# First sequence of an attention and sign-weight FFN kernel: output-weight loads four chunks later, x columns ahead of the sign stores, weight sums spread over the chunks, query splits first

## The diff under test

In the sync queue, the four loads of W_out stand in chunks 12 to 15 of the loop instead of 8 to 11. After the loop, the spread of the row scales and the x columns of the next sequence stand ahead of most sign stores; the rest of the stores follow the load of `res`. On VectorE, the sums and differences of the weight quarters are single operations over chunks 2 to 7 and 10 to 13 instead of groups of four in chunks 2, 3, 10 and 11; the weight rests follow in pairs (chunks 9, 10, 14, 15), and ScalarE's high parts move with them. After the chunks, the query rests 0 and 1 are made after two and four residual rows. TensorE's wait for all four row sums ahead of the seven products becomes three waits, each ahead of the product that reads them.

```diff
             for c in range(RING, H):
                 up_raw(c)
-                if c >= 2 * RING and c < 3 * RING:
-                    late_piece(K + (c - 2 * RING))
+                if c >= KEEP:
+                    late_piece(K + (c - KEEP))
...
                     store_scales()
+                    spread_scales()
                     for c in range(RING, 2 * RING):
                         keep_down(c)
-                    spread_scales()
-                    for c in range(2 * RING, KEEP):
-                        keep_down(c)
-                    for c in range(KEEP, H):
-                        keep_up(c)
                     sp.wait_ge(up_signed, H)
                     for k in range(K):
                         if k:
                             sp.wait_ge(down_signed, KEEP + k + 1)
                         sp.dma_start(xz[:, k, :], x_cols[1, k]).then_inc(x1_in[k], 16)
-                        keep_down(KEEP + k)
+                        if k:
+                            keep_down(2 * RING + k - 1)
                     sp.wait_ge(wout_set, K)
                     sp.dma_start(res[:], x[b].rearrange("(r p) d -> p r d", p=P)).then_inc(res_in, 16)
+                    keep_down(KEEP - 1)
+                    for c in range(KEEP, H):
+                        keep_up(c)
+                    for c in range(KEEP, H):
+                        keep_down(c)
...
-                    if first and 4 <= c < 8:
-                        weights_hi(0, c - 4)
-                    if first and c >= 12:
-                        weights_hi(1, c - 12)
+                    if first and 5 <= c < 9:
+                        weights_hi(0, c - 5)
+                    if first and 13 <= c < 15:
+                        weights_hi(1, 2 * (c - 13))
+                        weights_hi(1, 2 * (c - 13) + 1)
...
                     if first and c == 2:
-                        weight_parts(base, 0)
+                        weight_part(0, 0)
                     if first and c == 3:
-                        weight_quarters(base, 0)
-                    if first and 5 <= c < 9:
-                        weights_lo(0, c - 5)
+                        weight_part(0, 1)
+                        weight_part(0, 2)
+                    if first and c == 4:
+                        weight_part(0, 3)
+                        weight_quarter(base, 0, 0)
+                    if first and 5 <= c < 8:
+                        weight_quarter(base, 0, c - 4)
+                    if first and 9 <= c < 11:
+                        weights_lo(0, 2 * (c - 9))
+                        weights_lo(0, 2 * (c - 9) + 1)
                     if first and c == 10:
-                        weight_parts(base, 1)
+                        weight_part(1, 0)
                     if first and c == 11:
-                        weight_quarters(base, 1)
-                    if first and c >= 13:
-                        weights_lo(1, c - 13)
+                        weight_part(1, 1)
+                        weight_part(1, 2)
+                        weight_part(1, 3)
+                    if first and 12 <= c < 14:
+                        weight_quarter(base, 1, 2 * (c - 12))
+                        weight_quarter(base, 1, 2 * (c - 12) + 1)
+                    if first and 14 <= c:
+                        weights_lo(1, 2 * (c - 14))
+                        weights_lo(1, 2 * (c - 14) + 1)
...
                 if first:
-                    weights_lo(1, 3)
-                    for r in range(R):
-                        residual(base, b, r)
+                    residual(base, b, 0)
+                    residual(base, b, 1)
+                    query_lo(b, 0)
+                    residual(base, b, 2)
+                    residual(base, b, 3)
+                    query_lo(b, 1)
                 landed(base, count[0])
                 ffn_scaled(b, 0)
                 ffn_scaled(b, 1)
                 ffn_added(b, 0)
                 ffn_added(b, 1)
-                query_lo(b, 0)
-                if first:
-                    query_lo(b, 1)
-                    query_lo(b, 2)
+                query_lo(b, 2 if first else 0)
...
-                pe.wait_ge(sz_set, b * 4)
                 product(x0, quarter(0, 0, 0), K_TOP, True)
                 product(z, quarter(0, 1, 0), K_LOW, True)
+                pe.wait_ge(sz_set, b * 4 - 3)
                 product(w, summed_quarter(S1, 0), T1, True)
```

More of the change, by code:

```diff
@@ L864, in products, with weight_part @@
                                         kvb[:, slot, 1, :], ALU.mult).then_inc(prod_set, 1)
-            def weight_parts(base, half):
+            def weight_part(half, i):
                 if half:
@@ L871, in weight_parts, with weight_quarter @@
                     dve.wait_ge(acc_set, 1)
[L872 to L876, removed]
+                slot = (K_TOP, V_TOP, V_LOW, K_LOW)[i]
+                step(nc.vector.tensor_tensor(sums[i], win_hi[:, slot, half, :].bitcast(F32),
+                                             win_lo[:, slot, half, :].bitcast(F32), ALU.add))
+            def weight_quarter(base, half, i):
                 landed(base, count[0])
[L879 to L884, removed]
+                if i >= 2:
+                    dve.wait_ge(t_set, half * 4 + i)
+                out, less = ((0, 0), (1, 1), (2, 0), (3, 2))[i]
+                whole = (1, 2, 2, 3)[i]
+                nc.vector.tensor_tensor(sums[out], sums[whole], sums[less], ALU.subtract).then_inc(t_set, 1)
             def weights_lo(half, i):
@@ L1204, in keys_values_7 @@
                 pe.wait_ge(zt_set, b * K + K)
-                pe.wait_ge(sz_set, b * 4)
                 product(x0, quarter(0, 0, 0), K_TOP, True)
                 product(z, quarter(0, 1, 0), K_LOW, True)
+                pe.wait_ge(sz_set, b * 4 - 3)
                 product(w, summed_quarter(S1, 0), T1, True)
                 pe.wait_ge(kv_biased, kv_done(b, D1A))
+                pe.wait_ge(sz_set, b * 4 - 1)
                 product(x0, summed_quarter(S2, 0), T2, False)
@@ L1212, in keys_values_7 @@
                 pe.wait_ge(kv_biased, kv_done(b, D3A))
+                pe.wait_ge(sz_set, b * 4)
                 product(w, summed_quarter(S4, 0), V_LOW, False)
```

## What the kernel has to compute

```python
xn = layernorm(x)                              # (8, 512, 512)
# attention part
Xn = layernorm(xn) * gamma + beta
Q, K, V = split(Xn @ W_in + b_in, 3)           # W_in 512 x 1536
K, V = rotary(K, 256), rotary(V, 256)
A = 0.5 * sum_rows(K / |K| * V / |V|) + 0.5
attn = (A * Q) @ W_out + b_out + xn
# FFN part, weights reduced to their signs
hidden = relu(einsum('bsd,hd->bsh', xn, sign(up)) * up_scale)      # 2048 hidden
ffn = einsum('bsh,dh->bsd', hidden, sign(down)) * down_scale * output_scale
out = x + attn + ffn
```

## Where the time went without the edit

| what | value |
|---|---|
| median of 3 runs | 849.9 us |
| profiled execution: its own time / its span | 849.68 us / 847.9 us |
| TensorE matmul (PE) busy | 818.7 us, 97% |
| VectorE (DVE) busy | 587.8 us, 69% |
| ScalarE (ACT) busy | 318.2 us, 38% |
| GpSimd (POOL) busy | 157.7 us, 19% |
| chain of work that ended last | PE 87%, DVE 7%, DMA 2%, POOL 2% |

### Its profile

How to read it: one execution, slowest core, us unless ns; L and a number is a source line. 1 busy time by engine, 2 the same in 40 slices (tenths; PEclk the granted TensorE clock), 3 DMA queues, 4 the chain that set the end, 5 groups by cost and what they waited for, 6 DMA issues and landing times.

```text
span 847.9 us, 11650 instructions
## 1 busy us (share of the span) xinstructions
PE 818.7 (97%) x3598; PEld 670.3 (79%) x3598; DVE 587.8 (69%) x1084; ACT 318.2 (38%) x599; POOL 157.7 (19%) x170
## 2 busy tenths in 40 slices
PE   6996978999999999999999999999999999999998
PEld 4874856888888888888888888888888888888886
DVE  7884498866859568685677658685786947867323
ACT  3545623333324335153243433343342433414322
POOL 5377020310204002130012102030021300222000
PEclk9997999999999999999999999999999999999999
DMA  7538861365342551435613554226524265124511
GB/s 276 174 112 309 295 226 50 114 185 173 101 143 65 187 165 58 148 107 178 173 49 113 183 162 123 90 95 187 172 74 148 78 190 167 57 79 125 137 38 49
DMA packets 64438, 117.85 MB, mean 139 GB/s; under 512 B 8096, under 2 KB 8224, under 8 KB 64416
## 3 DMA queue, kind: packets, MB, share of 16 engines
q1 hardware_dynamic: 64416, 117.58, 44.0%
HBM read 100.74 MB, written 16.81 MB: 139 GB/s over the span
## 4 chain that ended last, share of the span: by engine, by line
PE 87%; DVE 7%; DMA 2%; POOL 2%; issue 1%; SPq 1%; ACT 1%; ACTq 0%; DVEq 0%; POOLq 0%
PE bank L1258 13%; PE bank L1244 13%; PE bank L1259 13%; PE bank L1245 13%; PE bank L1129 7%; PE bank L1131 7%; PE bank L1130 7%; PE bank L1186 5%; PE bank L1188 5%; PE bank L1187 5%; DVE win_lo L797 1%; PE bank L1266 1%; DMA xz<-in_x_cols 1%; DMA xz<-in_down 1%; POOL bout_bc L476 1%
## 5 line engine op out<-in xcount | busy, mean ns | idle before, releaser
L1244 PE MATMUL bank<-zt_hi,up_ring 128*128 128x512 f32 x512 | 200.4, 391 | 0.0
L1245 PE MATMUL bank<-zt_lo,up_ring 128*128 128x512 f32 x512 | 199.5, 390 | 0.0
L1258 PE MATMUL bank<-down_ring,hid_hi 128*128 128x512 f32 x480 | 188.1, 392 | 5.4 <-DVE hid_lo L945 5.3
L1259 PE MATMUL bank<-down_ring,hid_lo 128*128 128x512 f32 x480 | 187.6, 391 | 0.0
L945 DVE TENSOR_TENSOR hid_lo<-full,hid_hi 128x512 fp32r<-128x512 f32 x128 | 96.1, 756 | 131.1 <-ACT hid_hi L623 131.1
L622 ACT ACTIVATE full<-bank,uscale_c 128x512 f32<-128x512 f32 x128 | 88.1, 688 | 236.0 <-PE bank L1245 229.5
L1244 PEld LDWEIGHTS bank<-zt_hi,up_ring 128*128 128x128 f32 x512 | 96.4, 188 | 19.9
L1245 PEld LDWEIGHTS bank<-zt_lo,up_ring 128*128 128x128 f32 x512 | 96.3, 188 | 19.9
L1258 PEld LDWEIGHTS bank<-down_ring,hid_hi 128*128 128x128 f32 x480 | 90.5, 189 | 26.7 <-DVE hid_lo L945 7.7
L1259 PEld LDWEIGHTS bank<-down_ring,hid_lo 128*128 128x128 f32 x480 | 90.6, 189 | 18.6
L609 ACT ACTIVATE junk<-kvb 128x512 bf16<-128x512 f32 x64 | 40.4, 631 | 161.3 <-DVE kvb L819 156.0
(11 more groups left out here) (166 smaller groups left out, 1344.2 us busy)
## 6 DMA issues: line engine op xcount, KB each, us to landing
up_ring<-sign_store SPq DMA_DIRECT2D x112, 256.0 KB, 2.6
down_ring<-sign_store SPq DMA_DIRECT2D x112, 256.0 KB, 2.6
res<-in_x SPq DMA_DIRECT2D x8, 1024.0 KB, 7.2
out<-res SPq DMA_DIRECT2D x32, 256.0 KB, 2.0
xz<-in_x_cols SPq DMA_DIRECT2D x6, 1024.0 KB, 5.3
xz<-in_up SPq DMA_DIRECT2D x16, 256.0 KB, 3.8
xz<-in_down SPq DMA_DIRECT2D x16, 256.0 KB, 4.0
sign_store<-up_ring SPq DMA_DIRECT2D x16, 256.0 KB, 4.3
```

The source lines that it names most:

```text
L1244: mm(bank[:], sign[:, k, :], zt_hi[:, k, :], start=(k == 0), stop=False)
L1245: last = mm(bank[:], sign[:, k, :], zt_lo[:, k, :], start=False, stop=(k == K - 1))
L1258: mm(banks[r][:], hid_hi[:, c % HID_SLOTS, s], sign, start=(c == 0), stop=False)
L1259: last = mm(banks[r][:], hid_lo[:, c % HID_SLOTS, s], sign, start=False, stop=(c == H - 1))
```

## On the chip

Run time went down by 1.8%.

The changed kernel takes 834.74 us (median of 4 runs, 834.38 to 835.50) against 849.77 us for the kernel before beside it: 15.0 us less, ratio 0.9823 with a 95% interval of 0.9806 to 0.9840. The profiled execution took 834.38 us with a span of 832.6 us. The forecast was 833.4 us, between 829 and 840 us.

What follows compares the result with a forecast made beforehand. TensorE, busy for 97% of the span, was taken as the bound. Its first-sequence terms, 1.76 + 8.03 + 4.23 + 3 + 1 - 1.5 = 16.5 us, taken from 849.9 us gave 833.4 us, 8 times in 10 between 829 and 840 us.

Steps and rivals of the forecast that it cites:

- The queue's stall, 8.03 us: First sequence, down product of chunk 5: raw down weights queue behind the first output-weight load; this 8.03 us wait should vanish.
- the 3 us for low clock: First sequence, after the waits: some 17 matmuls at about 0.2 us more, over both clock dips, 3 us to gain.
- The wait of 1.76 us for the weight sums: Down product of chunk 4: VectorE's sums and differences, spread over six chunks, fit between the halves; 1.76 us gained.
- 1.5 us for the crowded last chunks: Chunks 12 to 15: each carries one VectorE operation more, so 1.5 us of the gain comes back.
- The late wait of 4.23 us: Down product of a late chunk: x columns some 3 to 5 us earlier cover most of the wait; 4.23 us counted.
- The query order, 1 us: Output product: two queries split before the residuals finish, the third still follows four FFN operations; 1 us of 2.72 us counted.
- Slower by VectorE's crowded last chunks: Raw weights still stall, last chunks stop TensorE 4 us in each of four, clock low: some 852 us; slower 0.03.
- No gain in the later sequences: Sequences after the first: nothing gained, as TensorE hardly waits in them.

## Looking back

### Why the prediction was right in its sum, and where its reasons were off

The forecast was 16.5 us faster; measured were 15.0 us. The main cause of the outcome: the x columns of the second sequence are used by VectorE 15.53 us earlier (at 91.70 against 107.23 us), and from there to the last rest of the query VectorE is the bound. That stretch took 30.60 us before the change and 30.80 us after it. Two thirds of the gain come from the sync queue no longer standing before the first W_out load: with the four loads alone moved in the kernel before, the columns are used 10.98 us earlier and the kernel takes 9.8 us less.

The chain of waits of the changed kernel shows this path in order of time (start, length, what). Between the last two pieces shown it stays on VectorE, but for gaps in which VectorE waits for no other engine:

```profile
86.62 5.06 DMA xz<-in_x_cols
91.70 1.17 DVE xz L782
...
123.24 0.50 PE bank L1144
```

What holds the column load until 86.62 us is the sync queue itself. The last sign of the up weights, which the load waits for, begins on ScalarE at 80.97 us and takes 0.63 us. The queue stands from 79.79 to 83.76 us for the round trip of the row scales and then issues four sign stores:

```profile
79.36 0.43 SPq L377 DMA_DIRECT2D row_scales<-nxt  x1
83.76 0.33 SPq L381 DMA_DIRECT2D kvb<-row_scales  x1
84.14 2.44 SPq L319 DMA_DIRECT2D sign_store<-sz_hi  x4
86.62 1.63 SPq L398 DMA_DIRECT2D xz<-in_x_cols  x2
```

The kernel before issues those four stores inside the same wait. With the stores there and the columns still early, the columns could land up to 2.4 us sooner, an estimate from the length of the four stores. VectorE could use 1.31 us of that, for so long it waits for the first columns. This was not tried.

Term by term:

- **The queue's stall, 8.03 us and, of the 3 us for low clock, the 2 us of the ten slow matmuls behind it: right.** It was said that the queue would reach the moved load at about 62 us and the wait would vanish. The queue came there at 62.9 us, stood 2.3 us, and TensorE did not wait once between 44 and 90 us. With the loads put back alone the kernel took 844.78 us, 10.0 us more than the changed kernel; with the loads moved alone in the kernel before it took 839.67 us, 9.8 us less.
- **The wait of 1.76 us for the weight sums, less 1.5 us for the crowded last chunks: right as a pair.** Together they were forecast at 0.3 us. With the sums put back in groups, and the rest left changed, TensorE waits 1.76 us again, and the kernel took 835.13 us, 0.4 us more than the changed one and within the spread of its runs (834.14 to 837.88). The columns are used 2.27 us later there, but VectorE's stretch is 1.15 us shorter: spreading the sums had pushed two differences of 0.69 us into it.
- **The late wait of 4.23 us, counted in full, with about 1 us of low clock behind it: the step that failed.** The columns were to come 3 to 5 us earlier against the chunks, and as a half may be two chunks late, TensorE's wait in the late down products would mostly go. Against the chunks the columns came 3.5 us earlier (15.53 us less the 12.06 us by which the bias product moved). But TensorE still waits 3.86 us there, where it waited 5.28 us in all, and the low clock is back. Behind the last up product there is nothing between one down product and the next, so VectorE's 4 us per chunk show at once. The sum had 5.2 us for this term; with the old order of stores put back the kernel took 838.63 us, 3.9 us more. These 1.3 us are most of the 1.5 us by which the sum was too high.
- **The query order, 1 us: right.** With the old order put back the kernel took 835.60 us, 0.9 us more, and its trace has 0.97 us of VectorE waiting for ScalarE that the changed kernel lacks. The runs overlap, so the trace and not the median carries this point. Counting TensorE's waits at the output product would have given 2.7 us (3.49 us before, 0.77 us after); of these the query order has 0.9 us (1.68 us of waits with the old order) and the earlier columns 1.7 us (2.49 us with the old order of stores).
- **Slower by VectorE's crowded last chunks: the mechanism came, its size did not.** It was said that these chunks might stop TensorE for 4 us each, with its clock low. TensorE's clock did fall there (0.66 granted between 100 and 110 us, the lower of its two levels, 1.2 in place of 2.4 GHz, for part of that stretch, after the wait of 2.06 us). It cost nothing that the end would show: with three of the four column chunks normalised after the last hidden half, two of those waits were gone and VectorE's stretch was no shorter (31.16 us); the time was 835.33 us, and TensorE waited 5.63 us at the output product instead.
- **No gain in the later sequences: right.** From the last query half to the end of the span it takes 710.1 us in both kernels.

Taken back one at a time the four parts are worth 10.0, 3.9, 0.9 and 0.4 us, 15.2 us in all against 15.0 us together. So the sum came near by good prices for the loads, the sums and the queries, and not because large errors cancelled; what it lacked is the reason why the parts add up, which is VectorE's stretch of constant length.

A part of the length of VectorE's stretch shows in its timeline in the changed kernel, for the same operations and shapes while GpSimd works (its sums of row quarters run from 106.77 to 113.17 us) and after it:

```profile
106.66 0.55 DVE L954 TENSOR_SCALAR res<-res,cur 128x512 f32<-128x512 f32 x1
107.24 1.67 DVE L956 TENSOR_TENSOR res<-res,bout_bc 128x512 f32<-128x512 f32 x1
...
113.65 0.53 DVE L954 TENSOR_SCALAR res<-res,cur 128x512 f32<-128x512 f32 x1
114.22 0.69 DVE L956 TENSOR_TENSOR res<-res,bout_bc 128x512 f32<-128x512 f32 x1
```

The Trainium skill, page "SBUF — State Buffer", section "Who interferes with whom", says that a VectorE instruction with two SBUF inputs contends with a GpSimd instruction that reads SBUF, since the second input comes through an interface that both share. The trace agrees: 1.67 us against 0.69 us. Two residual rows and a query rest, the same five operations, take 6.99 us from 106.66 us and 2.96 us from 113.65 us, to the start of the next operation at 116.61 us; so an estimate of what GpSimd's sums add to the stretch is 4.0 us. What the stretch would be without them was not tried.

### What to carry to other kernels

Look for the stretch in which an engine other than the busiest one works without a stop, and measure from the event that starts it to the one that ends it: if that length stays the same in every variant (29.7 to 31.8 us here), a change is worth what it moves the start or takes out of the stretch, and the single waits of the busiest engine in it are not prices to be added up. What comes after the stretch has to be looked at too: in the one variant in which TensorE left it with a low clock, 1.9 us were lost behind it. Where one queue issues all transfers in program order, a wait that is harmless for its own transfer holds back everything behind it; four transfers moved four chunks back were worth 10 us of the 15. Work that is moved out of a wait lands somewhere: ask first whether it lands in the bound stretch.

### What was not expected of the hardware

- Some of VectorE's tiny operations stretch too while GpSimd works. In the changed kernel the scales of the rows fell into the splits of W_in and W_out, and an operation on 128x8 elements took 1.15 us, where the kernel before, with GpSimd idle, shows 0.17 us. It ended at 75.17 us, and the GpSimd instruction that had begun just ahead of it at 75.16 us. Six others in the same run of operations kept 0.15 to 0.21 us. First VectorE and GpSimd of the changed kernel, then VectorE of the kernel before:

```profile
74.02 1.15 DVE L732 SCALAR_TENSOR_TENSOR inv<-st,inv 128x8 f32<-128x8 f32 x1
```

```profile
73.86 1.30 POOL L466 TENSOR_TENSOR win_lo<-res,win_hi 128x512 fp32r<-128x512 f32 x1
```

```profile
86.04 0.17 DVE L729 SCALAR_TENSOR_TENSOR inv<-st,inv 128x8 f32<-128x8 f32 x1
```

- A store of 4 KB held the queue about as long as one of 256 KB would: the row scales were issued at 79.36 us and their spread, which waits for them alone, at 83.76 us, 4.4 us later (4.5 us in the kernel before, from 91.43 to 95.95 us). The four sign stores of 256 KB behind them took 4.5 us from issue to landing by the median, while the median of all seven stores of row scales is 2.3 us. Why the first took so long is open. With the sign stores behind that wait and not inside it, this is 4 us in which the queue of the changed kernel issues nothing.
